# Input projections of a triangle-multiplication chain: block-diagonal weights over 128 rows, or two tokens in two row tiles of 64

## The diff under test

The block-diagonal weights go. `project` takes a pair of tokens at a time: the even token's 64 rows of `xnT` and the odd token's 64 rows are multiplied, each in its own row tile, by the plain 64 x 320 weights in `wfold`, and go to two banks of their own. Three pairs of banks take turns. The sigmoid and the gating follow by pairs: four of each a tile in place of two. ScalarE's part of the normalising is cut in two pieces between the sigmoids, and the gate store moves from the end of ScalarE's round to behind its first sigmoid. VectorE's list is reordered, and it normalises 3, 3 and 2 tokens in layers 0, 1 and 3 in place of 5, 5 and 3. The output projection keeps a block-diagonal 128 x 128 weight. The MLP's code is the same in both kernels.

```diff
-VALUES = 4 * C
-GATES = 6 * C
+VALUES = 2 * C
+GATES = 3 * C
...
-DVE_TOKENS = {(0, 0): 5, (0, 1): 2, (1, 0): 5, (1, 1): 2, (2, 0): 1, (3, 0): 3, (3, 1): 2}
+DVE_TOKENS = {(0, 0): 3, (0, 1): 2, (1, 0): 3, (1, 1): 2, (2, 0): 1, (3, 0): 2, (3, 1): 2}
...
-        wpair = work[:, 10368:10368 + 2 * (PROJ + C)]
+        w_out = work[:, 10368:10368 + 2 * C]
...
-        GATE_BANK = (2, 6)
+        PAIR_BANKS = (0, 2, 6)
...
-            def pair_weights(q):
+            def output_weights(q):
...
                 for h in range(2):
                     rows = slice(C * h, C * h + C)
-                    for lo, src, width in ((0, 0, VALUES // 2), (VALUES, 2 * C, GATES // 2), (2 * PROJ, PROJ, C)):
-                        last = dve.tensor_copy(wpair[rows, lo + h * width:lo + (h + 1) * width], wfold[rows, q, src:src + width])
+                    last = dve.tensor_copy(w_out[rows, C * h:C * h + C], wfold[rows, q, PROJ:PROJ + C])
                 last.then_inc(w_step, 1)
...
-            def store_pairs(l, half, t, b):
+            def store_pair(l, pair, t, b):
 
                 q = TRIANGLES[l]
-                k = 2 * (TILES * q + t) + half
+                n = PAIRS * (TILES * q + t) + pair
+                bank = PAIR_BANKS[n % 3]
+                u0 = 2 * pair
                 dst = pairs[:].rearrange("p s c n -> p (s c) n")
                 gates = sig[:, b, :].rearrange("p (u g) -> p u g", u=U)
-                values = ps[:, half, :].rearrange("p (u k) -> p u k", u=HALF)
-                u0 = HALF * half
-                if l == 3 and half == 0:
+                if l == 3 and pair == 0:
                     dve.tensor_copy(mask_t[:, b, :], mask_sb[:, cols(t)]).then_inc(mask_ready, 1)
                     dve.wait_ge(mask_ready, t + 1)
-                dve.wait_ge(proj_ready, k + 1)
-                dve.wait_ge(sig_ready, k + 1)
+                dve.wait_ge(sig_ready, n + 1)
                 if l == 3:
-                    for u in range(HALF):
+                    for u in range(2):
                         last = dve.scalar_tensor_tensor(
                             out=dst[:, :, bass.ds(t * U + (u0 + u), 1)].rearrange("p k o -> p (k o)"),
-                            in0=values[:, u, :], scalar=mask_t[:, b, u0 + u:u0 + u + 1],
+                            in0=ps[:, bank + u, 0:VALUES], scalar=mask_t[:, b, u0 + u:u0 + u + 1],
                             in1=gates[:, u0 + u, 0:2 * C], op0=ALU.mult, op1=ALU.mult)
                 else:
-                    last = dve.tensor_tensor(dst[:, :, bass.ds(t * U + u0, HALF)].rearrange("p k u -> p u k"),
-                                             values, gates[:, u0:u0 + HALF, 0:2 * C], ALU.mult)
+                    last = dve.tensor_tensor(dst[:, :, bass.ds(t * U + u0, 2)].rearrange("p k u -> p u k"),
+                                             ps[:, bank:bank + 2, 0:VALUES], gates[:, u0:u0 + 2, 0:2 * C], ALU.mult)
                 last.then_inc(pair_stored, 1)
...
-                    pair_weights(q)
-                    pipeline(dve, layer_norm(l, 0, xn, 2, [(0, lambda t, b: store_pairs(l, 0, t, b)),
-                                                                (0, lambda t, b: store_pairs(l, 1, t, b))]))
-                    dve.wait_ge(pair_stored, 2 * TILES * (q + 1))
+                    output_weights(q)
+                    pipeline(dve, [(3, lambda t, b, r: ln_moments(l, 0, t, b, r), RING),
+                                   (0, lambda t, b: store_pair(l, 0, t, b)),
+                                   (2, lambda t, b: ln_shift(l, 0, t, b)),
+                                   (3, lambda t, b: ln_var(l, 0, t, b)),
+                                   (0, lambda t, b: store_pair(l, 1, t, b)),
+                                   (2, lambda t, b, r: normalise(l, 0, xn, t, b, r), RING),
+                                   (0, lambda t, b: store_pair(l, 2, t, b)),
+                                   (0, lambda t, b: store_pair(l, 3, t, b))])
+                    dve.wait_ge(pair_stored, PAIRS * TILES * (q + 1))
...
-            def normalise(l, side, dst, dst_used, t, b, r):
-
+            HALF_ONE, HALF_TWO, BOTH = (0,), (1,), (0, 1)
+
+            def normalise(l, side, dst, dst_used, t, b, r, halves=BOTH):
                 n = ln_base(l, side) + t
-                act.wait_ge(shift_step, n + 1)
-                dst_used(t)
-                if side:
-                    apart()
-                for u in range(DVE_TOKENS[l, side], U):
+                if 0 in halves:
+                    act.wait_ge(shift_step, n + 1)
+                    dst_used(t)
+                    if side:
+                        apart()
+                first = DVE_TOKENS[l, side]
+                middle = (first + U) // 2
+                for u in range(first if 0 in halves else middle, U if 1 in halves else middle):
                     if side == 0:
                         src = normed[:, r, u * C:(u + 1) * C]
                     else:
                         src = pairs[:, 0, :, bass.ds(t * U + u, 1)].rearrange("p c o -> p (c o)")
                     last = act.activation(dst[:, r % dst.shape[1], u * C:(u + 1) * C], src, ACT.Identity,
                                           scale=ln_s[:, b, RSTD, u:u + 1], bias=ln_s[:, b, SHIFT, u:u + 1])
-                last.then_inc(xn_act, 1)
-
-            def gates(q, half, t, b):
-                n = TILES * q + t
-                if half == 0:
-                    wait_free(act, gate_stored[b], landed(16, n - 2, b))
-                    wait_free(act, pair_stored, 2 * (n - 1))
-                act.wait_ge(gates_ready, 2 * n + half + 1)
-                bank = GATE_BANK[half]
-                act.activation(sig[:, b, :].rearrange("p (k g) -> p k g", k=PAIRS)[:, 2 * half:2 * half + 2, :],
-                               ps[:, bank:bank + 2, 0:GATES], ACT.Sigmoid).then_inc(sig_ready, 1)
+                if 1 in halves:
+                    last.then_inc(xn_act, 1)
+
+            def gates(q, pair, t, b):
+                tile = TILES * q + t
+                n = PAIRS * tile + pair
+                if pair == 0:
+                    wait_free(act, gate_stored[b], landed(16, tile - 2, b))
+                    wait_free(act, pair_stored, PAIRS * (tile - 1))
+                act.wait_ge(proj_ready, n + 1)
+                bank = PAIR_BANKS[n % 3]
+                act.activation(sig[:, b, 2 * GATES * pair:2 * GATES * (pair + 1)].rearrange("p (e g) -> p e g", e=2),
+                               ps[:, bank:bank + 2, VALUES:PROJ], ACT.Sigmoid).then_inc(sig_ready, 1)
 
             def store_gate(q, t, b):
-                act.wait_ge(sig_ready, 2 * (TILES * q + t + 1))
+                act.wait_ge(sig_ready, PAIRS * (TILES * q + t + 1))
                 act.dma_start(tokens(gate_dram[TILES * q + t]),
                              sig[:, b, :].rearrange("p (u g) -> p u g", u=U)[:, :, 2 * C:3 * C]).then_inc(gate_stored[b], 16)
...
                     q = TRIANGLES[l]
                     xn_transposed = lambda side: lambda t: wait_free(act, xnT_psum, tr_base(l, side) + t - (1, 3)[side])
                     pipeline(act, [(0, lambda t, b: gates(q, 0, t, b)),
-                                   (1, lambda t, b: evacuate_xnT(tr_base(l, 0) + t, t, b, proj_ready, 2 * (TILES * q + t - 1))),
+                                   (-1, lambda t, b: store_gate(q, t, b)),
+                                   (1, lambda t, b: evacuate_xnT(tr_base(l, 0) + t, t, b, proj_ready, PAIRS * (TILES * q + t - 1))),
                                    (0, lambda t, b: gates(q, 1, t, b)),
-                                   (2, lambda t, b, r: normalise(l, 0, xn, xn_transposed(0), t, b, r), RING),
-                                   (-1, lambda t, b: store_gate(q, t, b))])
-                    act.wait_ge(pair_stored, 2 * TILES * (q + 1))
+                                   (2, lambda t, b, r: normalise(l, 0, xn, xn_transposed(0), t, b, r, HALF_ONE), RING),
+                                   (0, lambda t, b: gates(q, 2, t, b)),
+                                   (2, lambda t, b, r: normalise(l, 0, xn, xn_transposed(0), t, b, r, HALF_TWO), RING),
+                                   (0, lambda t, b: gates(q, 3, t, b))])
+                    act.wait_ge(pair_stored, PAIRS * TILES * (q + 1))
...
-            def project(l, half, t, b):
-
-                n = 2 * (TILES * TRIANGLES[l] + t) + half
-                if half == 0:
+            def project(l, pair, t, b):
+
+
+                q = TRIANGLES[l]
+                n = PAIRS * (TILES * q + t) + pair
+                if pair == 0:
                     pe.wait_ge(xnT_ready, tr_base(l, 0) + t + 1)
-                wait_free(pe, sig_ready, n - 1)
-                for k in range(2):
-                    last = pe.matmul(ps[:, GATE_BANK[half] + k, 0:GATES], xnT[:, b, (2 * half + k) * P:(2 * half + k + 1) * P],
-                                     wpair[:, VALUES:VALUES + GATES], start=True, stop=True)
```

(28 more changed lines are left out.)

## The program it belongs to

```python
def triangle(z):                        # layers 0, 1 and 3 (layer 3 also multiplies left and right by a mask)
    z = layer_norm(z)
    left  = (z @ Wa + ba) * sigmoid(z @ Wga + bga)
    right = (z @ Wb + bb) * sigmoid(z @ Wgb + bgb)
    out = einsum('bikc,bjkc->bijc', left, right)
    return (layer_norm(out) @ Wo + bo) * sigmoid(z @ Wgo + bgo)

def mlp(x):                             # layer 2, both products on row-wise quantized values
    ab = fp8_linear(layer_norm(x), w1)
    a, b = split(ab, 2)
    return fp8_linear(relu(a) * b, w2)

for l, f in enumerate((triangle, triangle, mlp, triangle)):
    x = x + f(_gn(x))
```

## Where the time went without the edit

| | |
|---|---|
| time, median of 3 (lowest to highest) | 1909.69 us (1905.93 to 1915.94) |
| profiled execution: its time, its span | 1910.86 us, 1909.1 us |
| busy over the span: PE, DVE, ACT, POOL | 70%, 84%, 60%, 55% |
| granted TensorE clock, mean | 0.853 |
| the chain that ended last: issue, PE, DVE, ACT, POOL, DMA | 33%, 28%, 15%, 10%, 8%, 4% |

### Profiler output for the unedited kernel

One profiled execution on the slowest core, in us unless ns is written; L12 is line 12 of the kernel. 1 busy time (PEld: TensorE's weight loads), 2 busy tenths in 40 slices (PEclk: granted clock), 3 DMA queues, 4 the chain that ended last, 5 costly groups with the idle time before them and its releaser, 6 DMA issues.

```text
span 1909.1 us, 29191 instructions
## 1 busy us (share of the span) xinstructions
PE 1332.1 (70%) x8880; PEld 884.1 (46%) x8880; DVE 1604.4 (84%) x3965; ACT 1152.5 (60%) x2464; POOL 1056.8 (55%) x730
## 2 busy tenths in 40 slices
PE   5579998799699988997000005667666669998765
PEld 1146667665366667664000002333333337777654
DVE  6899981698799943997999998999999879992488
ACT  2246661699365632996444447777777537772498
POOL 7288850487688801775867650333333478870254
PEclk8779999899899989899555555898989789999789
DMA  6034435487344443776222211444444624435377
GB/s 245 0 86 106 108 77 145 121 227 212 92 105 106 96 120 86 201 197 174 66 61 63 58 39 28 103 100 109 111 100 100 134 82 111 111 89 140 106 257 249
DMA packets 408828, 225.43 MB, mean 118 GB/s; under 512 B 343456, under 2 KB 343776, under 8 KB 408672
## 3 DMA queue, kind: packets, MB, share of 16 engines
q1 hardware_dynamic: 270240, 185.81, 35.7%
q10 hardware_dynamic: 138432, 37.76, 8.5%
HBM read 114.97 MB, written 66.06 MB: 95 GB/s over the span
## 4 chain that ended last, share of the span: by engine, by line
issue 33%; PE 28%; DVE 15%; ACT 10%; POOL 8%; DMA 4%; SPq 0%; ACTq 0%; DVEq 0%; POOLq 0%
PE ps L1085 10%; ACT work L945 7%; PE ps L1090 7%; PE ps L1046 4%; POOL work L503 4%; PE ps L1075 4%; PE ps L1165 3%; DMA gate_dram<-work 3%; POOL work L457 3%; DVE stats L683 2%; ACT work L931 2%; DVE ln_s L699 1%; DVE work L710 1%; DVE work L604 1%; DVE pairs L801 1%
## 5 line engine op out<-in xcount | busy, mean ns | idle before, releaser
L497 POOL TENSOR_TENSOR ln_s<-ln_s,half_power 128x8 f32<-128x8 f32 x252 | 418.8, 1662 | 366.7 <-DVE ln_s L692 315.4
L1046 PE MATMUL ps<-work,ones 128*128 128x512 f32 x504 | 283.0, 678 | 56.5 <-ACT work L907 46.2
L1085 PE MATMUL ps<-work 128*128 128x384 f32 x864 | 318.8, 492 | 2.1 <-ACT work L931 2.1
L1179 PE MATMUL ps<-w1s,pairs 64*128 64x256 bf16 (+1 forms) x864 | 105.7, 362 | 280.4 <-DMA pairs<-pairs 240.8
L956 ACT ACTIVATE work<-ps 128x768 f32<-128x768 f32 x216 | 175.4, 812 | 170.8 <-DMA gate_dram<-work 136.8
L945 ACT ACTIVATE work<-pairs,ln_s 128x64 f32<-128x64 f32 x648 | 262.7, 490 | 17.7 <-DVE ln_s L699 17.7
L503 POOL TENSOR_TENSOR work<-pairs,work 128x512 f32<-128x512 f32 x36 | 75.9, 2109 | 270.4 <-DVE pairs L864 270.4
L1090 PE MATMUL ps<-work 128*128 128x256 f32 x864 | 222.8, 380 | 0.0
L489 POOL TENSOR_TENSOR work<-work,gn_rstd 128x512 f32<-128x512 f32 x144 | 185.0, 1286 | 62.4 <-DVE work L648 56.9
L1179 PEld LDWEIGHTS ps<-w1s,pairs 64*128 64x128 bf16 x864 | 34.2, 103 | 373.8 <-issue 273.3
L1090 PEld LDWEIGHTS ps<-work 128*128 128x128 f32 x864 | 165.4, 191 | 69.7 <-issue 1.8
(11 more groups left out here) (125 smaller groups left out, 2761.7 us busy)
## 6 DMA issues: line engine op xcount, KB each, us to landing
work<-x_mid SPq DMA_DIRECT2D x144, 256.0 KB, 2.9
gate_dram<-work ACTq DMA_DIRECT2D x108, 256.0 KB, 3.1
work<-gate_dram SPq DMA_DIRECT2D x108, 256.0 KB, 3.4
work<-in_x_in SPq DMA_DIRECT2D x72, 256.0 KB, 2.8
work<-x_nat SPq DMA_DIRECT2D x144, 128.0 KB, 3.1
x_mid<-work SPq DMA_DIRECT2D x72, 256.0 KB, 2.6
work<-pairs SPq DMA_DIRECT2D x96, 96.0 KB, 3.0
work<-pairs ACTq DMA_DIRECT2D x96, 96.0 KB, 3.1
```

The source lines that it names most:

```text
L497: pool.tensor_tensor(ln_s[:, b, RSTD, :], ln_s[:, b, VAR, :], half_power[:, 0:U], ALU.pow)\
L1046: last = pe.matmul(ps[:, bank, :], ones[:], src[:, b, :], start=first, stop=end, skip_group_check=True)
L1085: last = pe.matmul(ps[:, GATE_BANK[half] + k, 0:GATES], xnT[:, b, (2 * half + k) * P:(2 * half + k + 1) * P], wpair[:, VALUES:VALUES + GAT ...
```

## Timing with the edit

New time over old: 0.9825, so faster.

The kernel after takes 1877.94 us (median; 1877.75 to 1880.13) against 1910.06 before in the same comparison: ratio 0.9825, 95% interval 0.9802 to 0.9847. The prediction was 1867 us within 1835 to 1900. The gain, 1.75%, is clear of the noise but under 2%.

What follows compares the result with a forecast made beforehand. The prediction took four engines ending close together in the three input stages, plus waits between them, to bound the kernel: 36 tiles x (0.5 + 0.5 + 0.2) = 43 us less, giving 1867 us, range 1835 to 1900.

Steps and rivals of the forecast that it cites:

- TensorE falls to about 3.5 us a tile: Input stages: two 64-row halves run together, so TensorE needs about 3.5 us a tile and no longer sets the pace.
- The ratio read from the channel products: Half-row matmuls there took 45.1 us against 66.4 for as many full-row ones; applied to TensorE's time in the input stages.
- Layers 0 and 1 at 4.45 us a tile: Input stages of layers 0 and 1: 4.45 us a tile, waits included, 0.5 us a tile less in each.
- four engines that end close together at 4.1 to 4.5 us: Input stages: TensorE, VectorE, ScalarE and POOL (GpSimd) were all to end at 4.1 to 4.5 us a tile, before waits.
- Layer 3 at 4.55 us a tile, 7 us saved: Input stage of layer 3: 4.55 us a tile, waits included, 0.2 us less for each of 36 tiles.
- VectorE was full before, and two normalised tokens fewer save 2 x 0.44 us: Input stages of layers 0 and 1: VectorE, busy all the time, saves 2 x 0.44 us a tile, leaving about 4.2.
- The store of the gates to DRAM, issued earlier, falls behind ScalarE's work: Input stages: the gate store, keeping ScalarE idle 1.9 us a tile, is issued nearly a microsecond earlier and mostly hidden.
- The way to the other side: Input stages: TensorE stays at 4.9 us a tile, finer hand-over adds 0.2, for 1930 us; slower had chance 0.07.
- The best case, near 1840: Input stages: at best POOL's (GpSimd's) 4.15 us a tile sets the pace, for a total near 1840 us.

## Looking back

### Why the total came close and layer 3 was wrong

The kernel went from 1910.1 to 1877.9 us, 32 us less where 43 were forecast. At 1.75% this counts, with changes under 2% taken as none, as the outcome "same", which had been given a chance of 0.1 against 0.83 for "faster". The main cause is the one that was named: TensorE was the floor of the input stages of layers 0 and 1, and the two 64-row halves of a projection overlap. With 128-row matmuls against half-empty weights put back in the changed kernel and nothing else, layer 1's stage took 173.5 us in place of 160.1, with TensorE busy in 100 of 100 us.

That the total came so close is in part luck. Layers 0 and 1 gave 16.7 and 20.6 us where 18 each were forecast, layer 3 lost 10.7 where 7 were to be saved, and 6.5 us came from outside these stages, where the forecast had no change.

- *TensorE falls to about 3.5 us a tile.* Right: in layer 1 it was busy 82.67 us in 100 at 4.41 us a tile, 3.65 us. The ratio read from the channel products (0.68) was near the projections' own, 340.1 / 541.6 = 0.63 for as many columns. The Trainium skill's "TensorEngine Tiling (Array Packing)", section "Key Properties", says that different tiles can run their weight loads and matmuls in parallel; the trace agrees, with 541.6 / 340.1 = 1.59 times the pace. The granted clock, 1.00 before, was 1.00 in layer 1 and 0.98 in layer 3.
- *Layers 0 and 1 at 4.45 us a tile.* Right in size: 4.41 us, stages of 160.5 and 160.1 us after 177.2 and 180.7. But the reason given, four engines that end close together at 4.1 to 4.5 us, was wrong, and that 4.45 came out is luck: VectorE had 3.6 us of work a tile where 4.2 were forecast, ScalarE 3.8 where 4.1 were. (The sum also took 0.5 us a tile for each of these layers; its own rates, 5.0 and 4.45, make 0.55, and 47 us in all.) GpSimd was nearest to full (92.82 us in 100), and with its two large operations, the subtraction and the multiplication of 512 elements, cut to 8 elements layer 1's stage still took 158.8 us. A ring of waits between ScalarE and VectorE had become the limit: ScalarE's last sigmoid of a tile, VectorE's last store (values times gates), its moments (for mean and variance), the next tile's first store and the shift (an instruction of 8 elements for the normalising's offset), then ScalarE's tokens (its part of the normalising), a sigmoid, tokens and the last sigmoid again. With GpSimd's operations cut in both, the shift moved ahead of the moments brought layer 1 from 158.8 to 152.1 us.
- *Layer 3 at 4.55 us a tile, 7 us saved.* Wrong, and this is the step that failed: it took 5.14 us, and the stage 184.4 us, 10.7 more than before. The sum added up each engine's work and put the ends side by side; it never followed the order of the waits. In layer 3 the ring also holds a mask copy and one more token of ScalarE, and its one turn is 5.14 us while no engine is busy more than 81 us in 100. With the shift moved ahead of the moments, and no work changed, the kernel took 1864.2 us and layer 3's stage 178.6 in place of 184.4 us. With GpSimd's two large operations cut to 8 elements and the shift in its place the stage took 183.3 us, with both 164.8 us: the ring made layer 3 slow, and once moved, the shift had been held up by GpSimd.
- *VectorE was full before, and two normalised tokens fewer save 2 x 0.44 us.* Mis-read: a full row was taken for work. A token takes 0.25 us when nothing disturbs it; the 0.44 us before held time in which VectorE stood still for GpSimd. A round of layer 1 in the timeline of the kernel before:

```profile
606.70 2.19 DVE L710 TENSOR_SCALAR work<-work,ln_s 128x64 f32<-128x64 f32 x5
...
607.57 1.26 POOL L489 TENSOR_TENSOR work<-work,gn_rstd 128x512 f32<-128x512 f32 x1
```

  The five tokens end at 608.89 us, the multiplication at 608.83 us. After the change the tokens come while GpSimd takes a power of 8 elements, which does not hold them (a round of layer 1 in the kernel after):

```profile
598.33 1.64 POOL L497 TENSOR_TENSOR ln_s<-ln_s,half_power 128x8 f32<-128x8 f32 x1 [0.32 <-DVE ln_s L691]
...
598.59 0.74 DVE L709 TENSOR_SCALAR work<-work,ln_s 128x64 f32<-128x64 f32 x3
```

  That placing mattered more than the load that was moved: with the tokens' old split (5, 5 and 3 on VectorE) put back in the changed kernel, it took 1953.7 us, slower than before the change, and with GpSimd's two large operations cut to 8 elements too, 1877.1 us. Part of the difference is TensorE's granted clock, 0.86 in layer 1 without the cut and 1.00 with it; but a round at 1.00 took 5.65 us without it and 4.62 with it.
- *The store of the gates to DRAM, issued earlier, falls behind ScalarE's work.* Right: ScalarE had waited 37.3 us in 100 for it in layer 1, and no such wait is left in the trace. What that gave was not tested by itself.
- *The way to the other side,* halves that do not overlap or a lower clock, for 1930 us, did not happen. The way that did cost time was the ring. (The best case, near 1840, is GpSimd's 4.15 us a tile in layers 0 and 1 with layer 3 about as forecast; with 4.15 in all three it would be 1827.)

Still open: what the other parts of the change gave in layer 1 beyond the 64-row halves (7.2 of 20.6 us), where the 6.5 us outside the input stages come from, how the cost of the old split divides between the hold-up and the clock, and why that split, undisturbed by GpSimd, still takes 166.8 us in layer 1.

### What to carry to other kernels

When a change removes the floor of a stage, do not take the next fullest engine for the new limit: walk the waits of one round from an instruction back to itself, and add the durations on the way; small instructions count with all that stands ahead of them in their engine's list. A busy share is not work: compare an instruction's duration with its shortest in the same trace, and look at what ran on the neighbouring engine when it was long. Before work is moved between engines, look at where in the round it will land.

### What the runs showed of the hardware

Three kinds of VectorE operations between SBUF and SBUF stood still while GpSimd subtracted or multiplied 512 elements: the normalising of a token, a copy, and the shift, which has two inputs in SBUF. The shift of 8 elements went from 0.16 to 0.63 us, a mask copy of 8 elements from 0.16 to 0.51 us, and the shift, the copy and, in the kernel before, the last of five tokens ended within 0.06 us of GpSimd's end; where more tokens were still to come, they followed then. With GpSimd's operations cut to 8 elements all three were short again (0.16 us, 0.16 us and 0.24 us a token). The moments (0.86 us a tile) and the stores, which read PSUM (0.70 us for two in layer 3), kept their lengths beside the same GpSimd operations. The Trainium skill's "SBUF — State Buffer", section "SBUF: two separate sides", describes a port pair as an exclusive lock, held for the whole instruction by GpSimd or by a VectorE instruction that is in a two-port mode or has two inputs in SBUF. For subtraction and multiplication the traces agree; for GpSimd's power of 8 elements they differ, and the measurement decides here: in the 1.64 us that the profile gives it, three tokens of VectorE ran through in 0.74 us, 0.25 us each, as long as without it.

The same instructions can run in two lasting rhythms. With 128-row matmuls put back in the changed kernel, layer 1 took 4.75 us a tile and layer 0 5.69 us, nearly throughout (gate stores at 620.09 and 624.84 us, and at 204.75 and 210.44 us in the timeline), at a granted clock of 1.00 in both. In layer 1 three tokens of VectorE came just ahead of GpSimd's multiplication and took 0.73 us, in layer 0 they came together with it and took 1.83 us, and GpSimd's next subtraction then waited 0.63 us for them. What puts a layer into one or the other was not tested.
